# Eight-stage gated block on one core: the residual kept token-major, layernorm statistics on VectorE, and stage 4 routed to one expert per token

**Trace summary.** The page is one execution under the profiler, slowest core; times in us unless marked ns, Lnnn a source line. Parts: engine busy times, 40 slices in busy tenths (PEclk is TensorE's granted clock), DMA queues, the critical chain, the costliest instruction groups (busy, mean ns, idle before and its releaser), DMA issues.

```text
span 3129.5 us, 35988 instructions
## 1 busy us (share of the span) xinstructions
PE 2504.3 (80%) x12937; PEld 1352.8 (43%) x12937; DVE 1665.1 (53%) x3481; ACT 1340.4 (43%) x2291; POOL 745.9 (24%) x756
## 2 busy tenths in 40 slices
PE   3889888888899999888888887777678887724994
PEld 2654344444444444444444443444334343413663
DVE  6761376777612202355545545888687877421334
ACT  2546444444423322555565654333244444512441
POOL 8830022222200000000000000222223222575553
PEclk8889999999999999899999999888899999756997
DMA  5400000000099200000000000000000000212335
GB/s 177 135 34 1 17 10 10 9 18 10 1 203 203 38 0 0 27 1 14 1 14 1 0 1 1 1 1 0 7 14 8 15 14 1 79 52 59 82 81 189
DMA packets 163735, 119.48 MB, mean 38 GB/s; under 512 B 27532, under 2 KB 143823, under 8 KB 163561
## 3 DMA queue, kind: packets, MB, share of 16 engines
q1 hardware_dynamic: 136144, 77.51, 11.9%
q0 software_dynamic: 11232, 26.89, 2.6%
q10 hardware_dynamic: 16184, 12.78, 1.3%
HBM read 57.23 MB, written 60.43 MB: 38 GB/s over the span
## 4 chain that ended last, share of the span: by engine, by line
PE 55%; DVE 24%; POOL 8%; ACT 7%; issue 4%; DMA 1%; ACTq 1%; SPq 0%; POOLq 0%; DVEq 0%
PE ps L1066 7%; DVE arena L976 4%; PE ps L1939 4%; POOL disp L1886 4%; PE ps L279 3%; POOL arena L954 3%; DVE arena L969 3%; PE ps L1239 3%; PE ps L1240 3%; PE ps L1678 3%; DVE arena L844 2%; PE ps L1228 2%; PE ps L284 2%; PE ps L1959 2%; PE ps L698 2%
## 5 line engine op out<-in xcount | busy, mean ns | idle before, releaser
L1066 PE MATMUL ps<-arena,w1e 128*128 128x512 f32 x512 | 230.6, 593 | 3.2 <-DVE arena L1149 3.2
L1256 POOL TENSOR_TENSOR arena<-arena 128x512 f32<-128x512 f32 x16 | 16.3, 1039 | 886.8 <-DVE arena L1369 454.4
L976 DVE TENSOR_REDUCE arena<-arena 128x8 f32<-128x512 f32 x256 | 163.0, 678 | 89.0 <-ACT arena L931 84.1
L306 DVE TENSOR_TENSOR arena<-ps,arena 128x512 f32<-128x512 f32 x128 | 82.3, 686 | 207.5 <-ACT arena L301 207.4
L954 POOL TENSOR_TENSOR arena<-arena 128x512 f32<-128x512 f32 x64 | 90.8, 1419 | 361.1 <-DVE arena L979 361.1
L1152 DVE SCALAR_TENSOR_TENSOR arena<-ps,fold,arena 128x512 f32<-128x512 f32 x16 | 11.3, 747 | 304.2 <-ACT arena L1103 304.2
L1470 POOL TENSOR_TENSOR arena<-arena 128x512 f32<-128x512 f32 (+1 forms) x32 | 71.2, 2243 | 422.7 <-DVE arena L1462 422.7
L279 PE MATMUL ps<-x_res,cst 128*128 128x512 f32 x256 | 137.5, 668 | 31.3 <-DVE x_res L726 11.4
L1893 POOL DMA_INDIRECT ydst<-arena x136 | 133.2, 979 | 108.8 <-DVE arena L2115 86.5
L2124 DVE TENSOR_TENSOR arena<-ps,arena 128x512 f32<-128x512 f32 x68 | 47.1, 692 | 200.6 <-ACT arena L2016 200.6
L945 ACT ACTIVATE arena<-ps 128x512 f32<-128x512 f32 x128 | 76.4, 597 | 173.4 <-PE ps L892 173.4
(11 more groups left out here) (333 smaller groups left out, 5876.2 us busy)
## 6 DMA issues: line engine op xcount, KB each, us to landing
disp<-blank SPq DMA_DIRECT2D x4, 8450.0 KB, 90.3
arena<-ctxT SPq DMA_DIRECT2D x48, 256.0 KB, 2.7
arena<-disp SPq DMA_DIRECT2D x136, 65.0 KB, 1.9
arena<-ydst SPq DMA_DIRECT2D x32, 256.0 KB, 5.1
arena<-in_upw POOLq DMA_DIRECT2D x9, 512.0 KB, 5.2
arena<-in_dnw POOLq DMA_DIRECT2D x9, 512.0 KB, 4.0
arena<-in_x SPq DMA_DIRECT2D x16, 256.0 KB, 5.4
arena<-in_ctx SPq DMA_DIRECT2D x16, 256.0 KB, 6.2
```

Source lines behind the costliest of these rows:

```text
L976: dve.tensor_reduce(sums(u, b), prob[u][buf].rearrange("p (h k) -> p h k", h=HP), AX, ALU.add).then_inc(bs["sum"], 1)
L1066: pe.matmul(moe_bank[u][c][:], w1e[:, e, c * 128:(c + 1) * 128], xm[u][:, e, :], start=(e == 0), stop=False)
```

**Starting point.**

- time, median of 3: 3140.09 us (3135.81 to 3143.77)
- profiled execution: 3131.36 us, its span 3129.5 us
- busy share: PE, PEld, DVE, ACT, POOL: 80%, 43%, 53%, 43%, 24%
- granted TensorE clock over the span: 0.909
- chain that ended last: PE 55%, DVE 24%, POOL 8%, ACT 7%, issue 4%

**Task.**

```python
for layer in range(4):
    x = x + tanh(g_xattn[layer]) * xattn[layer](LN(x), ctx)
    x = x + tanh(g_ffn[layer])  * ffn[layer](LN(x))
# stage 1: causal linear attention by cumulative sums;  stage 2: linear, gelu, linear (butterflies folded)
# stage 3: 16-head attention, 64 queries x 64 keys per batch row
# stage 4: x -> h
def L1_ffn(x):
    logits = x @ W_router                       # 4 experts
    expert_idx = argmax(logits)
    h = gelu(x @ W1[e] + b1[e])                 # 128 -> 512, e = expert_idx of the token
    y = h @ Wo + bo + x                         # one Wo for all experts
    return layer_norm(y, gamma, beta)           # eps 1e-12
# stage 5: slot attention on ctx, three GRU iterations;  stage 6: fp4-quantised gated MLP, blocks of 16 features
# stage 7: 16-head attention;  stage 8: top-2 of 8 experts, SwiGLU
```

**Modification.**

`x_res` now holds tokens on partitions. The statistics of the layernorm are `bn_stats` and `bn_aggr` on VectorE, four tiles of 128 tokens a chunk; the reciprocal root is taken of 16 or fewer columns on ScalarE or GpSimd; VectorE normalises, TensorE transposes, ScalarE copies. The results of each sublayer are computed token-major (four matmuls of 128 columns where one of 512 stood) and added straight from PSUM; constant biases are added as rows by GpSimd. The statistics of the next step are issued inside the step before. In stage 4 every token is ranked within its expert, its row is sent to a DRAM buffer `disp1` by indirect DMA, up to 68 tiles of 128 rows are read back and multiplied with one expert each, and the results go to `y1dst` and are read back in order. `disp1` is filled with blank rows by two writes at the start of stage 2, and the four fills of `disp` are issued after the reads of `y1dst`, at the end of stage 4. `l2x_sp`, which loads the context of stage 5 on the same SyncE queue, is not changed.

```diff
-        def ln_pe(pe, s, i, fl, x_of=None, between=None, us=None):
+        def ln_stats(dve, s, i, fl, us=None):
             us = us or fl.us
-            for u in us:
-                pe.wait_ge(ln["done"], fl.free(s, i, u))
-                x_in = x_of(pe, i, u) if x_of else fl.xs(i, u)
-                pe.matmul(fl.centered[u][:], center, x_in, start=True, stop=True).then_inc(ln["xc"], 1)
-            for u in us:
-                pe.wait_ge(ln["sq"], s.before + fl.V(i, u))
-                if between:
-                    between(pe, i, u)
-                pe.matmul(fl.variance[u][:], mean, fl.sq[u], start=True, stop=True).then_inc(ln["var"], 1)
-
-        def ln_act(act, s, i, fl, between=None, load_tables=True, us=None):
-            us = us or fl.us
-            if load_tables:
-                act.preload_act_table_set(LN_EXP)
-            for u in us:
-                act.wait_ge(ln["xc"], s.before + fl.V(i, u))
-                act.activation(fl.sq[u], fl.centered[u][:], ACT.Square).then_inc(ln["sq"], 1)
-            if between:
-                between(act, i)
             for pair in (us[0:2], us[2:4]):
                 for u in pair:
-                    act.wait_ge(ln["var"], s.before + fl.V(i, u))
-                    act.activation(fl.sq[u], fl.variance[u][:], ACT.Ln, bias=eps(0)).then_inc(ln["lnv"], 1)
+                    for t in range(NT):
+                        last = dve.bn_stats(stats[:, u, t, :], fl.xs(i, u)[:, t * 128:(t + 1) * 128])
+                    last.then_inc(ln["st"], 1)
                 for u in pair:
-                    act.wait_ge(ln["lnv"], s.before + fl.V(i, u))
-                    act.activation(fl.rstd[u], fl.sq[u], ACT.Exp, scale=-0.5).then_inc(ln["rstd"], 1)
-
-        def ln_dve(dve, s, i, fl, into=None, us=None):
+                    dve.wait_ge(ln["st"], s.before + fl.V(i, u))
+                    for t in range(NT):
+                        last = dve.bn_aggr(mv[:, u, t, :], stats[:, u, t, :])
+                    last.then_inc(ln["mv"], 1)
+
+        def ln_rstd(act, s, i, fl, us=None):
+            us = us or fl.us
+            for pair in (us[0:2], us[2:4]):
+                if pair:
+                    a_, z_ = pair[0], pair[-1]
+                    act.wait_ge(ln["mv"], s.before + fl.V(i, z_))
+                    act.activation(rs[:, a_:z_ + 1, :], mv[:, a_:z_ + 1, :, 1], ACT.Ln, bias=eps(0)).then_inc(ln["lnv"], 1)
+                    act.wait_ge(ln["lnv"], next_log())
+                    act.activation(rs[:, a_:z_ + 1, :], rs[:, a_:z_ + 1, :], ACT.Exp, scale=-0.5).then_inc(ln["rstd"], 2)
+
+        logs = [0]
+        sums_ = [0]
+
+        def next_sum():
+            sums_[0] += 1
+            return sums_[0]
+
+        def next_log():
+            logs[0] += 1
+            return logs[0]
+
+        def ln_rstd_pool(pool, s, i, fl, us=None):
+            us = us or fl.us
+            for pair in (us[0:2], us[2:4]):
+                if pair:
+                    a_, z_ = pair[0], pair[-1]
+                    pool.wait_ge(ln["mv"], s.before + fl.V(i, z_))
+                    pool.tensor_scalar(rs[:, a_:z_ + 1, :], mv[:, a_:z_ + 1, :, 1], 1e-5, None, ALU.add).then_inc(ln["plus"], 1)
+                    pool.wait_ge(ln["plus"], next_sum())
+                    pool.tensor_tensor(rs[:, a_:z_ + 1, :], rs[:, a_:z_ + 1, :], power[:, 0:2 * NT].rearrange("p (u t) -> p u t", u=2),
+                                       ALU.pow).then_inc(ln["rstd"], 2)
+
+        def ln_norm(dve, s, i, fl, us=None, into=None):
             for u in us or fl.us:
-                dve.wait_ge(ln["rstd"], s.before + fl.V(i, u))
-                dve.tensor_tensor((into or fl.xn)[u], fl.centered[u][:], fl.rstd[u], ALU.mult).then_inc(ln["xn"], 1)
+                dve.wait_ge(ln["rstd"], s.before + fl.V(i, u | 1))
+                for t in range(NT):
+                    last = dve.tensor_scalar((into or tile_of)(fl, u, t), fl.xs(i, u)[:, t * 128:(t + 1) * 128],
+                                             mv[:, u, t, 0:1], rs[:, u, t:t + 1], ALU.subtract, ALU.mult)
+                last.then_inc(ln["xt"], 1)
+
+        def tile_of(fl, u, t):
+            return fl.xt[u][:, t * 128:(t + 1) * 128]
+
+        def ln_turn(pe, s, i, fl, us=None, source=None, free=True):
+            for u in us or fl.us:
+                if free:
+                    pe.wait_ge(ln["done"], fl.free(s, i, u))
+                pe.wait_ge(ln["xt"], s.before + fl.V(i, u))
+                for t in range(NT):
+                    last = pe.transpose(fl.turned[u][:, t * 128:(t + 1) * 128], (source or tile_of)(fl, u, t), eye)
+                last.then_inc(ln["tr"], 1)
+
+        def ln_keep(act, s, i, fl, into=None, us=None):
+            for u in us or fl.us:
+                act.wait_ge(ln["tr"], s.before + fl.V(i, u))
+                act.activation((into or fl.xn)[u], fl.turned[u][:], ACT.Copy).then_inc(ln["xn"], 1)
+
+        def add_row(pool, s, i, fl, row, ready, us=None):
+
+            for u in us or fl.us:
+                ready(u)
+                x_u = rows(fl.xs(i, u), NT)
+                pool.tensor_tensor(x_u, x_u, row.unsqueeze(1).to_broadcast([128, NT, 128]), ALU.add).then_inc(s["biased"], 1)
...
-                    for c in range(HC):
-                        last = pe.matmul(PB[u][:], wdn[:, c, :], g1[u][:, c, :], start=(c == 0), stop=(c == HC - 1))
+                    for t in range(NT):
+                        for c in range(HC):
+                            last = pe.matmul(PB[u][:, t * 128:(t + 1) * 128], g1[u][:, c, t * 128:(t + 1) * 128], wdn[:, c, :],
+                                             start=(c == 0), stop=(c == HC - 1))
...
+        def l0f_pool(pool):
+            after(pool, s0)
+            pool.wait_ge(W["folded"], 1)
+            for i in range(STEPS4):
+                ln_rstd_pool(pool, s1, i, four)
+                add_row(pool, s1, i, four, R_B0, lambda u: pool.wait_ge(ln["xt"], N4(s1, i, u)))
 
         def l0f_dve(dve):
             after(dve, s0)
             l0f_prep_dve(dve)
-            for i in range(0, STEPS4):
-                ln_dve(dve, s1, i, four)
-                add_t(dve, s1, i)
+            ln_stats(dve, s1, 0, four)
+            ln_norm(dve, s1, 0, four)
+            for i in range(STEPS4):
+                if i + 1 < STEPS4:
+                    ln_stats(dve, s1, i + 1, four)
+                    dve.wait_ge(ln["tr"], N4(s1, i, 3))
+                    ln_norm(dve, s1, i + 1, four)
+                for u in U4:
+                    dve.wait_ge(s1["biased"], V4(i, u))
+                    dve.wait_ge(s1["y"], V4(i, u))
+                    dve.scalar_tensor_tensor(xs4(i, u), PB[u][:], tg[:, 4:5], xs4(i, u), ALU.mult, ALU.add).then_inc(ln["done"], 1)
...
+        def l0f_sp(sp):
+            after(sp, s0)
+            sp.wait_ge(W["blank"], 16)
+            n = ROWS1 // 128 // 2
+            blanks = disp1.rearrange("(n p) f -> p n f", p=128)
+            for k in (0, 1):
+                sp.dma_start(blanks[:, k * n:(k + 1) * n, :], blank[:].unsqueeze(1).to_broadcast([128, n, ROW])).then_inc(padded1, 16)
 
...
         def l1f_sp(sp):
             after(sp, s2)
-            sp.wait_ge(W["blank"], 16)
+            sp.dma_start(late1, a["const"][:, at["late1"][0]:at["late1"][1]]).then_inc(s3["late"], 16)
+            sp.wait_ge(*n3("tables", 1))
+            for k in UU:
+                sp.wait_ge(routed1[k], 16 * 4 * NT * STEPS4 // 2)
+            for j in range(TILES1):
+                if j >= XRING:
+                    sp.wait_ge(*n3("xT", j - XRING + 1))
+                    sp.wait_ge(scattered1[j % YRING], 16 * ((j - XRING) // YRING + 1))
+                row = sp.value_load(tile_row1[0:1, j:j + 1], min_val=0, max_val=ROWS1 - 128)
+                sp.dma_start(xin1[j % XRING], disp1[bass.ds(row, 128), :]).then_inc(landed1[j % XRING], 16)
+            for k in range(YRING):
+                sp.wait_ge(scattered1[k], 16 * (TILES1 // YRING))
+            for n in range(NCH):
+                if n >= 4:
+                    sp.wait_ge(ln["done"], 3 * NCH + 4 + n - 3)
+                sp.dma_start(rows(back[n % 4], NT), y1dst.rearrange("(p t) f -> p t f", p=128)[:, NT * n:NT * n + NT, :])\
+                  .then_inc(y_in1[n % 4], 16)
             n = ROWS // 128 // PREFILL
             blanks = disp.rearrange("(n p) f -> p n f", p=128)
             for k in range(PREFILL):
                 sp.dma_start(blanks[:, k * n:(k + 1) * n, :], blank[:].unsqueeze(1).to_broadcast([128, n, ROW])).then_inc(padded, 16)
...
         def l1f_pe(pe):
             after(pe, s2)
-            for i in range(0, STEPS4):
-                ln_pe(pe, s3, i, four)
+            for i in range(STEPS4):
+                if i:
+                    pe.wait_ge(*n3("placed", i))
+                ln_turn(pe, s3, i, four, source=row_tile(i), free=(i == 0))
                 for u in U4:
                     pe.wait_ge(ln["xn"], N4(s3, i, u))
                     for t in range(NT):
```

(223 more changed lines are left out.)

557 lines of the change are left out of this document (304 added, 253 removed).

**Outcome.** New time over old: 1.0532, so slower.

The changed kernel takes 3306.41 us (median of 4, 3304.41 to 3310.92), the kernel before 3141.93 us in the same job (median of 4): a ratio of 1.0532, 95% interval 1.0511 to 1.0554. It is 5.3% slower. One of the four executions of the kernel before took 8312.5 us; the ratio leaves it out, and the median of the other three is 3140.09 us. The profiled execution has a span of 3309.1 us, at a granted TensorE clock of 0.843 (0.909 before).

What follows compares the result with a forecast made beforehand. The prediction took TensorE to bound most of the kernel (80% busy) and all of stage 4. It summed 3140 - 173 + 170 = 3137 us, took 3128 us for overlapping waits, and gave a range of 2950 to 3195 us.

Steps and rivals of the forecast that it cites:

- 173 us of gains: All stages: 70 us less in stage 4 plus 103 us less in the other seven, about 173 us together.
- the stall: Start of stage 5: context loads queue behind the moved fill on SyncE, about 170 us of standing, some 10 us hidden.
- a guess on overlapping waits: Whole kernel: overlapping waits may give back somewhat more than counted, so 3128 us was taken after a sum of 3137.
- 1.6 us per chunk and stage: Layernorm: VectorE gets perhaps 1.6 us per chunk more, while some 1.3 us per chunk and stage leave TensorE.
- 103 us of time: Gains outside stage 4: stage 1 20 us, stage 2 5, stage 3 35, stage 5 5, stage 6 8, stages 7 and 8 15 each.
- the 70 forecast: Stage 4: routing, tiles, and scatter tail with reading back sum to 350 us against 421 dense, 70 us less.
- 112 forecast: Stage 4 routing: 64 indirect DMAs at about 97 us, plus some 15 us of start.
- 205 forecast: Stage 4 tiles: 68 tiles at about 3 us of TensorE each, 205 us.
- The strongest way to the other side: Stages 3, 6 and 7: VectorE's statistics and small tile operations cost more than TensorE saves, full stall, about 3190 us.

**Why the prediction was wrong.**

**What made the kernel slower: stage 5 stands behind the fill.** The prediction said that the four blank writes of 8,450 KB, issued at the end of stage 4, would hold up stage 5's context loads on the same SyncE queue for about 170 us. It was 177 us more than before: the first product of stage 5 came 181.1 us after the end of stage 4, and 4.0 us after it in the kernel before. With those writes issued after stage 5's loads, and nothing else altered, the changed kernel took 3133.62 us instead of 3306.41 us, a ratio to the kernel before of 0.9993 (0.9981 to 1.0005). The kernel before with only its fill moved to the end of stage 4 took 3328.2 us, ratio 1.0611. This is shown, and it is the whole slowdown: apart from the fill, the two kernels take the same time. One detail of the step was different: the prediction let the loads queue behind the writes, but three quarters of the wait is SyncE itself, held 41 to 45 us at each of three issues, and only the last 49 us are the load's own landing. It also read the 90.3 us from issue to landing in the kernel before as one queue draining four writes in order; there too SyncE was held, up to 43.8 us at an issue, so that 90 us is the time of the two writes under way at once. The Trainium skill, "DMA: Bandwidth & Descriptors", section "Queues, rings and completion order", says that on each DMA engine descriptors of one issuing engine's queue are consumed in ring order; by that rule a load issued behind the writes waits for them, and the trace agrees with its 49.0 us against 2.75 us.

**The step that failed: 173 us of gains against the stall.** The prediction took 173 us off for everything else, which nearly cancelled the stall (3137 us), and went down to 3128 us by a guess on overlapping waits. The trace gives -42.9 us in stage 4, -13.6 in stage 2, -7.1 in stage 3, together about -5 in stages 7 and 8, +0.8 in stage 6, +22.9 in stage 5 and +47.6 in stage 1: +2.6 us in all. That it comes out near nothing is a coincidence of 69 us gained and 71 us lost. The fault was to take TensorE's saved work as time in every stage, and to treat VectorE's added work (put at 1.6 us per chunk and stage, 179 us in the seven stages other than 4; its busy time there grew by 214) as a risk and not as a term.

- *TensorE's saving was there, but it was not time.* TensorE's busy time fell by 313 us, 159 of them in stage 4 and 154 in the other seven, for which the prediction had counted 103 us of time. Only stage 2, where VectorE had room (busy 5.4 us of a step before, 14.3 after), shows the saving plainly: a step fell from 34.9 to 29.8 us. In stage 6 a step took 75.1 us before and 74.9 us after. The windows of one step, before and after (its length, busy us of PE, PEld, DVE, ACT, POOL, then the granted clock):

```profile
2071.67:2146.76 75.09, 54.14 (x184) 31.10 (x184) 62.94 (x89) 26.23 (x46) 17.81 (x8) 0.89 0.00 0
```

```profile
2201.41:2276.26 74.85, 48.11 (x224) 35.99 (x224) 70.54 (x133) 16.94 (x32) 21.58 (x12) 0.82 0.00 1
```

  TensorE does 6.0 us less in the step, VectorE 7.6 us more, and is busy 94% of it. With every `bn_stats` issued twice in the changed kernel with the fill behind stage 5's loads, 141 us more of VectorE work, that kernel took about 73 us longer (ratio 1.0224 against 0.9993), with 14.6 us in stage 3, 19.1 in stage 7 and 29.5 in stages 5 and 6. So VectorE stands on the path of these stages, and what it was given came off the gain; how much of each stage's gain went that way was not measured, as no run takes VectorE's new work out. The granted TensorE clock was also lower, 0.82 against 0.89 in this step: the products that both kernels have in it were busy 42.8 us against 39.5. No run holds the clock fixed, so what that cost in time is not separated.

- *Stage 1 became 47.6 us longer, not 20 shorter.* The first key and value product starts at 98.8 us, and at 69.8 us in the kernel before. The chain of waits ahead of it, after and before:

```profile
79.87 1.07 DVE arena L513
80.97 1.65 DVE stats L301 x8
...
85.22 12.31 DVE arena L345 x16
...
98.75 5.91 PE ps L611 x16
```

```profile
67.91 1.07 DVE arena L448
69.01 0.70 DVE arena L306
69.76 5.15 PE ps L549 x16
```

  `L513` and `L448` are the last passes of VectorE's preparation of weights and tables, which ends 12 us later; the statistics, the normalisation and the first transposes, which now stand ahead of the first product, are the other 17 us. Inside every step they stand in VectorE's order too, and the rest of the stage is 19 us longer. With GpSimd's weight folding cut to one stage of nine, stage 1 ended 58 us earlier in the changed kernel (its fill behind stage 5's loads) and 38 us earlier in the kernel before. Thus 20 us of the loss come from VectorE passes that are slower beside GpSimd, and 28 us are VectorE's added work, which stays when GpSimd is idle (8 of them in the preparation, which then ends at 60.5 against 52.3 us). The normalising pass takes 0.94 us in the median beside GpSimd's folding and 0.34 us without it. The Trainium skill, "SBUF — State Buffer", section "Who interferes with whom", says that VectorE in a two-port mode, which `tensor_scalar` can enter, contends with GpSimd for a port pair that the first to issue holds for the whole instruction, and that a VectorE instruction with two inputs from SBUF contends with a GpSimd instruction that reads SBUF. By that rule the normalising pass, if it runs in such a mode, and the two-input passes are slowed and passes with an input from PSUM are not, and the traces agree: 0.94 against 0.34 us, 1.21 against 0.68 us, and for the kernel before's product out of PSUM 0.68 us in stage 1, with GpSimd at work, at most 0.69 us.

- *Stage 4 gave 43 us of the 70 forecast.* Routing took 124 us (887 to 1010 us in the trace) against 112 forecast. The 64 indirect DMAs with their gaps were 82 us, less than the 97 put down for them, but the start took 25 us and not 15, and two handovers of 8.8 us were left out: the second and the third round of 16 DMAs start 29.2 and 29.1 us after the one before, though its DMAs are 20.4 us. GpSimd computes the reciprocal roots of a later step only after it has issued the round's DMAs, VectorE's normalisation sat idle 26.3 us for them, and the next ranking stands behind it in VectorE's order. The 68 tiles took 234 us (1014 to 1248 us), 3.44 us each, against 205 forecast: a tile buffer is reused only when its scatter has landed (2.35 us) and a new read takes 2 us more, and three times four bias additions of 1.27 us run on GpSimd ahead of a scatter. In the middle of the tile loop (chain of waits):

```profile
1107.27 4.95 POOL x_res L371 x4
...
1113.42 2.41 DMA y1dst<-arena
...
1116.63 1.99 DMA arena<-disp
1118.62 0.04 issue
1118.67 0.47 PE ps L1209
```

  TensorE's next tile waits for GpSimd's additions, then for the scatter, then for the read. The last scatter's landing and the reading back took 18 us and not 35.

- *Stage 5 was said to be 5 us shorter and became 22.9 us longer.* VectorE does the next step's layernorm ahead of the additions that release TensorE. With the two turned round, and the fill behind stage 5's loads, the stage was 10.8 us shorter (692.3 us from its context load to the first transposes of stage 6, 703.1 otherwise). The other 12 us were not separated further; the clock is at most a small part of them, as the products that both kernels have in a step of stage 5 were busy 132.3 us before and 133.2 us after (granted 0.93 and 0.90).

**The strongest way to the other side.** The prediction put the slow case at 3190 us, with VectorE costing more than TensorE saves in stages 3, 6 and 7. The loss came in stages 1 and 5, for which the prediction had put gains: stage 1 alone is 68 us from what was forecast. The full stall with gains of nothing gives the measured time: 3129.5 us of span before, 177.1 and 2.6 make the 3309 us after.

**What to carry to other kernels.**

Large writes and small loads on one issuing queue must be placed by what comes next on it: a fill that is free under a compute stage costs its full length at a stage boundary, whatever else the change saves. When work moves from one engine to another, price it on the receiving engine stage by stage, by the busy share of one step there; the saving of the first engine is time only where the second has room. And read a VectorE pass's price in a stretch where GpSimd does what it will be doing beside it.

**What the runs showed of the hardware.**

- SyncE is held at the issue of a large write while earlier ones drain: 40.9, 44.5 and 45.0 us for writes of 8,450 KB, with 195 GB/s in the mean from 1250 to 1460 us. Held there, SyncE issued nothing else: the first load of the next stage was issued at 1397.1 us, 130.9 us after the first write.
- Float32 products of 128 columns were not dearer than one of 512: in stage 2, with TensorE at its full clock of 2.4 GHz (granted 1.00), 64 of them took 14.29 us where 16 of 512 columns had taken 13.73 us, 0.22 us against 0.86 us each. The forecast had taken 0.27 us against 0.97.
- `bn_stats` of a 128x128 tile took 0.24 to 0.30 us everywhere, also beside GpSimd's folding; the pass that subtracts and multiplies was the one that grew, up to 2.6 us for a tile in stage 6 beside GpSimd's multiplications of 128x1408.
- GpSimd's power of 8 columns took 1.67 us in the median and of one column 0.59 us, where its addition of a constant took 0.24 us: two powers in a row are 3.5 us on the path of a step of stage 5.
